# First and last stage with four batches written out and no barriers between them, last stage's scores in one fp32r pass, recurrent stage's first value split six steps ahead

### What is the reference?

```python
def reference(...):
    x = _L0_xattn_ref(x, ctx_2048, mask, ...)      # GQA attention, out projection, residual, layer norm
    x = _L1_xattn_ref(x, ctx_2048, 0, ...)         # recurrence: s = k v + w * s over 512 tokens, then a gated FFN
    x = _L2_xattn_ref(x, ctx_2048, ...)            # the same with other weights
    x = _L3_xattn_ref(ctx_2048, x, key_mask, ...)  # attention of x over [ctx, x], out projection, rmsnorm, MLP
    return x

def _L3_xattn_ref(x, latents, attention_mask, ...):
    residual = latents
    h = jnp.concatenate([x, latents], axis=1)
    q = (latents @ q_w + q_b).reshape(b, k_len, NH, DH)
    kv = (h @ kv_w + kv_b).reshape(b, p + k_len, NH, DH, 2)
    kmat, v = (kv[..., 0], kv[..., 1])
    attn = jnp.einsum('bkhd,bnhd->bhkn', q, kmat) / DH
    attn = softmax(jnp.where(full_mask[:, None, None, :], attn, -jnp.inf), axis=-1)
    attn_out = jnp.einsum('bhkn,bnhd->bkhd', attn, v).reshape(b, k_len, H)
    attn_out = attn_out @ out_w + out_b + residual
    out = rmsnorm(attn_out, postnorm_w)
    out = _gelu(out @ mlp_w1 + mlp_b1) @ mlp_w2 + mlp_b2
    return out + residual
```

### Which lines change?

The hardware loops of the first and last stage become four batches written out one after the other, with semaphore counts that run on and no barrier or clearing between them. Loads for the next batch are waited for by their consumer. In the first stage the layer norm of a batch moves behind the projections of the next one, and its store with it. In the last stage queries and keys are split in two fp32r parts and not three bf16 ones, each head's score is one contraction of 96 rows and not two, the stack is fetched by six transfers a head from GpSimd's queue and not twelve from SyncE's, and loading at the start is waited for in pieces. In the recurrent stage the first split of an item moves to six steps before the item.

```diff
--- before.py
+++ after.py
-        self.k3_parts = nc.dram_tensor("k3_parts", (3, C, NK), BF16, kind="Internal").ap()
+        self.q3_parts = nc.dram_tensor("q3_parts", (2, C, L), F32, kind="Internal").ap()
+        self.k3_parts = nc.dram_tensor("k3_parts", (2, C, NK), F32, kind="Internal").ap()
...
-        def sp(b, following):
-            sp_.dma_start(xin[:, :, :], t["x"][b]).then_inc(sem["x_loaded"], 16)
+        def store_x(b):
+            for m in range(LT):
+                sp_.wait_ge(sem["x_ready"], b * LT + m + 1)
+                sp_.dma_start(xs[b, :, m, :], xin[:, m, :]).then_inc(sem["x_stored"], 16)
+
+        def sp(b):
             for i, m in enumerate(TILES):
-                slot = i % 2
+                I = b * NTILE + i
+                slot = I % 2
...
-                sp_.wait_ge(sem["parts_ready"], 3 * i + 3)
+                if b and i == 0:
+                    sp_.wait_ge(sem["scores_mm"], b * NT)
...
                     sp_.dma_start(stack[s * HD:(s + 1) * HD, heads, :],
                                   dst[n].rearrange("(h i) l -> i h l", i=HD)).then_inc(stacked, 16)
-            sp_.wait_ge(sem["proj_mm"], 5)
-            sp_.dma_start(xT[:, :, :], t["xT"][following]).then_inc(sem["xT_loaded"], 16)
-            sp_.wait_ge(sem["proj_mm"], 6)
-            sp_.dma_start(cT[:, :, :], t["cT"][following]).then_inc(sem["cT_loaded"], 16)
-            sp_.wait_ge(sem["z_ready"], NT)
-            sp_.dma_start(mask[:, :, :], t["mask"][following]).then_inc(sem["mask_loaded"], 16)
-            for m in range(LT):
-                sp_.wait_ge(sem["x_ready"], m + 1)
-                sp_.dma_start(xs[b, :, m, :], xin[:, m, :]).then_inc(sem["x_stored"], 16)
-            sp_.wait_ge(sem["xT_loaded"], 16)
-            sp_.wait_ge(sem["cT_loaded"], 16)
-            sp_.wait_ge(sem["mask_loaded"], 16)
-            sp_.wait_ge(sem["x_stored"], LT * 16)
-
-        def pe():
+            if b:
+                store_x(b - 1)
+                sp_.wait_ge(sem["x_stored"], b * LT * 16)
+            sp_.dma_start(xin[:, :, :], t["x"][b]).then_inc(sem["x_loaded"], 16)
+            if b + 1 < B:
+                sp_.wait_ge(sem["proj_mm"], b * (NTILE + 1) + NTILE + 1)
+                sp_.dma_start(xT[:, :, :], t["xT"][b + 1]).then_inc(sem["xT_loaded"], 16)
+                sp_.dma_start(cT[:, :, :], t["cT"][b + 1]).then_inc(sem["cT_loaded"], 16)
+                sp_.wait_ge(sem["z_ready"], (b + 1) * NT)
+                sp_.dma_start(mask[:, :, :], t["mask"][b + 1]).then_inc(sem["mask_loaded"], 16)
+            else:
+                store_x(b)
+                sp_.wait_ge(sem["x_stored"], B * LT * 16)
+
+        def pe(b):
+            if b:
+                pe_.wait_ge(sem["cT_loaded"], 16 * b)
+                pe_.wait_ge(sem["xT_loaded"], 16 * b)
+                pe_.wait_ge(sem["x_summed"], LT * b)
             for i, m in enumerate(TILES):
                 w, x, o = (wk, cT, 0) if m == CT else (wq, xT, m)
                 for k in range(CT):
...
+        def normalise_x(b):
             for m in range(LT):
-                dve_.wait_ge(sem["x_summed"], m + 1)
+                dve_.wait_ge(sem["x_summed"], b * LT + m + 1)
...
+            if b:
+                normalise_x(b - 1)
+            for step in range(STEPS):
...
+            if b == B - 1:
+                normalise_x(b)
...
+        def finish_x(b):
+            for m in range(LT):
+                pool_.wait_ge(sem["x_scaled"], b * LT + m + 1)
+                pool_.tensor_tensor(xin[:, m, :], xin[:, m, :], beta[:, :], ALU.add).then_inc(sem["x_ready"], 1)
...
-        with nc.Fori(0, B) as b:
-            sp(b, (b + 1) % B)
-            pe()
-            dve()
-            act()
-            pool()
-            sem.zero()
+        for b in range(B):
+            sp(b)
+            pe(b)
+            dve(b)
+            act(b)
+            pool(b)
+        sem.zero()
 
 
...
@@ -621,13 +674,14 @@
                     while any(streams):
                         ready = [s for s in streams if s and self.ready(s[0], T, streams, True)]
                         self.put(ready[0].pop(0), T)
-                    self.put(("split", item + 1, 0), T)
                 self.events.append(("spread", T // 2 + 1))
             if n % 4 == 0:
                 self.events.append(("first", T // 4))
             self.events.append(("recur", T))
-            if n % RS == RS - 6 and n // RS + 1 < CT:
-                self.put(("split", item, n // RS + 1), T)
+            if n % RS == RS - 6:
+                split = ("split", item, n // RS + 1) if n // RS < LAST else ("split", item + 1, 0)
+                if split[1] < ITEMS:
+                    self.put(split, T)
             self.group_steps(T)
             budget = min(budget + max(left, 0.0) / max(NREC - AHEAD - n, 1), MOST)
...
@@ -1416,13 +1470,12 @@
         hT = sb("l3_hT", [P, CT, NK])
         vt = sb("l3_v", [P, KT, C])
         part = sb("l3_part", [P, 4, L])
...
-        qf, rest = part[:, 0:2, :], part[:, 2:4, :]
+        qf, mi = part[:, 0:2, :], part[:, 3, :].bitcast(I32)
         fold = sb("l3_fold", [P, PD])
-        parts = sb("l3_parts", [P, 2, 3, L], BF16)
-        mi = sb("l3_mi", [P, L], I32)
+        parts = sb("l3_parts", [P, 2, 2, L], F32R)
         mb = sb("l3_mb", [P, NK])
         SR = 3
-        stack = sb("l3_stack", [P, SR, 2, L + NK], BF16)
+        stack = sb("l3_stack", [P, SR, L + NK], F32R)
...
-        st_flat = stack[:, :, :, :].rearrange("p a b c -> p (a b c)").bitcast(F32)
-        m2s = [st_flat[:, a * 2 * C:(a + 1) * 2 * C].rearrange("p (k c) -> p k c", k=2) for a in range(2)]
+        m2s = [part[:, 2 * a:2 * a + 2, :] for a in range(2)]
...
-            for dst, src in ((wq[:, :, :], t["l3_wq"]), (wv[:, :, :], t["l3_wv"]), (m1[:, :, :], t["l3_m1"]),
-                             (bv[:, :], t["l3_bv"].partition_broadcast(P)), (bo[:, :], t["l3_bo"].partition_broadcast(P)),
-                             (b2[:, :], t["l3_b2"].partition_broadcast(P)),
-                             (hT[:, :, 0:L], t["cT"][0]), (xnext, xs[0])):
-                sp_.dma_start(dst, src).then_inc(sem["weights"], 16)
-            for dst, src in ((wk[:, :, :], t["l3_wk"]), (wo[:, :, :], t["l3_wo"]), (vec[:, :], t["l3_vec"])):
-                act_.dma_start(dst, src).then_inc(sem["weights_act"], 16)
-            dve_.memset(mb[:, L:NK], 0.0).then_inc(sem["dve_step"], 1)
+            sp_.dma_start(xnext, xs[0]).then_inc(sem["xnext_loaded"], 16)
+            act_.dma_start(wk[:, :, :], t["l3_wk"]).then_inc(sem["first_loaded"], 16)
+            sp_.dma_start(hT[:, :, 0:L], t["cT"][0]).then_inc(sem["hT_loaded"], 16)
+            act_.dma_start(vec[:, :], t["l3_vec"]).then_inc(sem["first_loaded"], 16)
+            sp_.dma_start(wq[:, :, :], t["l3_wq"]).then_inc(sem["first_loaded"], 16)
+            sp_.dma_start(bv[:, :], t["l3_bv"].partition_broadcast(P)).then_inc(sem["first_loaded"], 16)
+            sp_.dma_start(wv[:, :, :], t["l3_wv"]).then_inc(sem["wv_loaded"], 16)
+            act_.dma_start(mi[:, :], t["keymask"][0].partition_broadcast(P)).then_inc(sem["keymask_loaded"], 16)
+            for dst, src in ((bo[:, :], t["l3_bo"].partition_broadcast(P)), (b2[:, :], t["l3_b2"].partition_broadcast(P)),
+                             (wo[:, :, :], t["l3_wo"]), (m1[:, :, :], t["l3_m1"])):
+                act_.dma_start(dst, src).then_inc(sem["later_loaded"], 16)
+            dve_.memset(mb[:, L:NK], 0.0).then_inc(sem["consts_ready"], 1)
             dve_.tensor_reduce(fold[:, :], ident[:, :].rearrange("p (q d) -> p d q", d=PD), axis=AX.X,
-                               op=ALU.add).then_inc(sem["dve_step"], 1)
-            sp_.wait_ge(sem["weights"], 8 * 16)
-            sp_.wait_ge(sem["weights_act"], 3 * 16)
-            sem.zero()
+                               op=ALU.add).then_inc(sem["consts_ready"], 1)
...
+        def sp(b):
+            if b:
+                sp_.wait_ge(sem["scores_mm"], b * NS)
+            for i in range(NP):
+                I = b * NP + i
+                sp_.wait_ge(sem["high_ready"], I + 1)
+                sp_.wait_ge(sem["low_ready"], I + 1)
+                sp_.dma_start(projected(i).rearrange("n p l -> p n l"),
...
+            if b:
...
-                sp_.wait_ge(sem["parts_ready"], 3 * i + 3)
-                sp_.dma_start(projected(i).rearrange("n p l -> p n l"),
-                              parts[:, i % 2, :, :]).then_inc(sem[f"parts_stored{i % 2}"], 16)
-
-            def fetch(h):
-                i, m = h % SR, h // 4
-                if h >= SR:
-                    sp_.wait_ge(sem["scores_mm"], (h - SR + 1) * LT)
-                for n in range(3 * m, 3 * m + 3):
-                    sp_.wait_ge(sem[f"parts_stored{n % 2}"], 16 * (n // 2 + 1))
-                d = slice(h * PD, (h + 1) * PD)
-                for st, (qn, kn) in enumerate((((0, 0, 0), (0, 1, 2)), ((1, 1, 2), (0, 1, 0)))):
-                    for slot in range(3):
```

(133 more changed lines are left out.)

373 lines of the change are left out of this document (220 added, 153 removed).

### Where does the old version spend its time?

How to read it: one execution, slowest core, us unless ns; L and a number is a source line. 1 busy time by engine, 2 the same in 40 slices (tenths; PEclk the granted TensorE clock), 3 DMA queues, 4 the chain that set the end, 5 groups by cost and what they waited for, 6 DMA issues and landing times. The chain is left out here.

```text
span 4745.6 us, 47591 instructions
## 1 busy us (share of the span) xinstructions
PE 3907.0 (82%) x16000; PEld 1862.3 (39%) x16000; DVE 2988.1 (63%) x4588; ACT 1521.5 (32%) x3119; POOL 1496.8 (32%) x1119
## 2 busy tenths in 40 slices
PE   6877878588787969878787976669999998998999
PEld 3443435333333333333333333224544543543453
DVE  4756757549997878888797888606603811840660
ACT  5665748311211211111111211015504612631550
POOL 1010110138666656565656665411002002001100
PEclk9988989889898979989898977789999999999999
DMA  5040313110011110101111110132112112211211
GB/s 133 14 82 28 69 38 58 73 45 18 27 45 54 53 62 20 62 26 44 45 45 53 37 53 18 45 140 77 44 65 82 51 58 81 64 55 64 75 45 64
DMA packets 115500, 262.06 MB, mean 55 GB/s; under 512 B 20512, under 2 KB 74656, under 8 KB 97696
## 3 DMA queue, kind: packets, MB, share of 16 engines
q1 hardware_dynamic: 113648, 254.24, 17.4%
q10 hardware_dynamic: 1584, 4.47, 0.3%
HBM read 215.12 MB, written 43.52 MB: 55 GB/s over the span
## 5 line engine op out<-in xcount | busy, mean ns | idle before, releaser
L1320 POOL TENSOR_TENSOR rw_S<-rw_S,rw_recept 128x512 f32<-128x512 f32 x512 | 727.3, 1428 | 601.4 <-DVE rw_S L1053 541.8
L1053 DVE TENSOR_TENSOR_SCAN rw_S<-rw_decay,rw_s,rw_kv 128x512 f32<-128x512 f32 x512 | 818.2, 1616 | 9.0
L977 PE MATMUL psum<-rw_xf,rw_w 128*128 128x512 f32 x1280 | 600.6, 619 | 11.1 <-DVE rw_xf L1163 6.4
L1815 POOL TENSOR_TENSOR l_part<-l_part,l_parts 128x512 f32<-128x512 f32 x48 | 55.4, 1154 | 1141.8 <-ACT l_parts L1767 1141.8
L435 ACT ACTIVATE l_p<-l_nz,l_nmax 128x512 f32<-128x512 f32 x512 | 365.7, 717 | 58.0 <-DVE l_nmax L371 56.7
L1784 ACT ACTIVATE l_p<-l_nz,l_nmax 128x1024 f32<-128x1024 f32 x256 | 294.7, 1151 | 247.6 <-DVE l_nmax L1707 245.8
L977 PEld LDWEIGHTS psum<-rw_xf,rw_w 128*128 128x128 f32 x1280 | 246.2, 198 | 324.1 <-issue 310.5
L277 PE MATMUL psum<-ident,l_p 128*128 128x128 f32 x2048 | 324.6, 283 | 48.0 <-ACT l_pT L427 44.2
L371 DVE CUSTOM_DVE_ANT_0 l_nz<-psum,l_mask 128x512 f32<-128x512 f32 x512 | 332.2, 685 | 41.8 <-PE psum L287 27.5
L901 PE MATMUL psum<-rw_value_parts,rw_pick 32*128 32x512 f32 x1024 | 216.7, 507 | 150.7 <-DVE rw_kv L1047 91.3
L1047 DVE TENSOR_TENSOR rw_kv<-psum,rw_key 128x1024 f32<-128x1024 f32 x256 | 312.5, 1221 | 31.0 <-PE psum L901 21.6
(11 more groups left out here) (205 smaller groups left out, 6277.5 us busy)
## 6 DMA issues: line engine op xcount, KB each, us to landing
rw_w<-in_rw_w SPq DMA_DIRECT2D x64, 1024.0 KB, 4.8
l_stack<-k_parts SPq DMA_DIRECT2D x384, 64.0 KB, 1.9
l_stack<-in_l_m SPq DMA_DIRECT2D x32, 512.0 KB, 3.5
k_parts<-l_parts SPq DMA_DIRECT2D x36, 384.0 KB, 2.5
q_parts<-l_parts SPq DMA_DIRECT2D x32, 384.0 KB, 4.1
l_qs<-q_parts SPq DMA_DIRECT2D x96, 128.0 KB, 4.4
l_stack<-q_parts SPq DMA_DIRECT2D x384, 32.0 KB, 1.8
rw_xf<-x_scratch SPq DMA_DIRECT2D x8, 1024.0 KB, 6.9
```

The source lines that it names most:

```text
L977: mm = pe_.matmul(ps, weight[:, k, m * P:(m + 1) * P], x[:, k, :], start=k == 0, stop=k == CT - 1)
L1053: dve_.tensor_tensor_scan(S[:, T % SLOTS, 1:L + 1], side["decay"][:, g, :], kvb[:, T % 2, :], s0[:, item % B, g, j:j + 1], ALU.mult, ALU.a ...
L1320: pool_.tensor_tensor(S[:, T % SLOTS, 0:L], S[:, T % SLOTS, 0:L], sides[item % 2]["recept"][:, g, :], ALU.mult).then_inc(sem["rS_ready"], 1)
```

### How fast was the old version?

| what | before |
|---|---|
| median of 3 runs | 4743.32 us (4741.09 to 4743.92) |
| the profiled execution, its own time | 4747.23 us |
| its span in the profile | 4745.6 us |
| TensorE / VectorE / ScalarE / GpSimd busy | 82% / 63% / 32% / 32% |
| mean granted TensorE clock | 0.899 |
| first stage, recurrent stage, last stage (read from the timeline) | 907, 2221, 1617 us |

### What was predicted before the run?

The prediction saw TensorE standing still across batch barriers and split waits, and busy with attention passes. Savings of 63 + 28 + 54 + 12 + 64 = 221 us gave 4523 us, range 4460 to 4600.

### Did it help?

Faster: a run takes 3.8% less time than it did.

The changed kernel takes 4561.22 us (median of 4 runs, 4560.12 to 4564.69) against 4743.62: the ratio is 0.9616, interval 0.96 to 0.9631, so 182 us less. The profiled execution spans 4559.8 us; TensorE is busy 84%, VectorE 65%, ScalarE 32%, GpSimd 36%, and the mean granted clock is 0.91.

A forecast was written before the change was run, and what follows sets the result against it.

The forecast's parts named there:

- First stage, forecast 63: First stage's three batch boundaries: without the barrier, first masked scores come about 21 us sooner at each, 63 us in all.
- Last stage, boundaries, forecast 54: Last stage between batches: the gap of about 20 us shrinks to some 3, counted as 18 each, 54 for three.
- Last stage, loading, forecast 12: Start of the last stage: the 52 us loading stretch loses about 12, since only the first weights gate it.
- Last stage, attention, forecast 64: Last stage's attention: fewer fp32r passes leave VectorE at 129.5 us; 158 falls to 142 us a batch, 64 in all.
- Recurrent stage, forecast 28: Recurrent stage: an earlier split saves 28 us, between TensorE's 56.7 us of split waits and VectorE's 21.6 us of broadcast waits.
- GpSimd's transfers: Last stage: six transfers a head, each holding GpSimd over 2.5 us, cost 80 us a batch, near 4900; slower's chance 0.04.

### Why was the prediction right in sum and where its terms were off?

The forecast was 4523 us, 221 less; measured are 4561 us, 182 less. Two terms were too large, by 31 and 18.5 us, and two too small, by 10 and 4, so the errors partly cancel; the fifth came out as forecast. The main cause of the gain is that TensorE no longer stands still between the batches of the first and last stage, and less long at the start of the last: 73.1 us of the first stage, 53.7 of the last stage's boundaries and 15.6 of its loading, 142 of the 186 us between the two profiled spans. The others are 33.4 of the last stage's attention and MLP and 9.5 of the recurrent stage.

- **First stage, forecast 63, measured 73.** The mechanism held: projections start 0.84 and not 24.84 us after the last residual add began. The forecast took the first masked scores as the point from which attention runs, and they do come 20.2 us sooner a boundary, against 21 forecast. It left out that ScalarE has all splits of a batch ahead of the first exponential. Before, that exponential came 4.4 us behind the masked scores; now the norm on VectorE falls into that wait, and the exponential comes 23.9 us sooner, which is what a boundary gained (24.0 from the last add of one batch to that of the next).
- **Mostly the drain, not the meeting.** With one barrier back between the batches, and early loads and orders kept, only 1.2 us came back in the first stage and 21.1 us over three boundaries of the last, where TensorE stands 3.3 us and restarts at a lower granted clock (0.66 in the next ten microseconds). With the norm put back ahead of the next projections, and no barrier, 12.2 us came back in the first stage, 4 a boundary. No run put back the whole chain of norm, store, barrier, clearing and loop. The trace of the kernel before divides it for the first boundary: of 24.84 us, 18.3 are norm, stores and their landing, 3.1 the clearing of 37 semaphores and the second barrier, and 3.3 the jump back of the hardware loop on TensorE's sequencer, which VectorE's did in 0.07.
- **Last stage, boundaries, forecast 54, measured 53.7.** Right, although the forecast's own figures (a gap of 20 us shrinking to 3) give 17 a boundary and it counted 18.
- **Last stage, loading, forecast 12, measured 15.6.** Right in size. The forecast's reason, that only the first weights gate the start, does not hold: the first projections wait 12.5 us for a bias that only the values need, which lands 6.8 us after the last of the weights that they read.
- **Last stage, attention, forecast 64, measured 33.** This is the term that was mis-sized. The forecast took 27 us of passes off TensorE in each batch, which leaves VectorE the busier engine with 129.5 us, and let it be busy nine tenths of the time: 142 us a batch. The same stretch took 150 us, with VectorE busy 129.7 us of it, 86%. In half a head (two of the four tiles of 128 queries) TensorE needed 4.63 us before, all of it its own work. The single fp32r pass brought that work to 3.82 us, but the half head only to 4.35. With the masking and row maximum of VectorE taken over half of the columns, the kernel takes 4506.93 us, 54.3 less in the last stage, so VectorE's masking is what held it. Leaving out one of two scores matmuls instead gained nothing (4562.3 us), and issuing each twice cost 52 us in the last stage. VectorE works in a loop with ScalarE and TensorE (masked scores, exponential, turn, copy): its own work is about 4.0 of the 4.35 us, and the rest is a wait for a turned tile, once a head. Whether VectorE's own time or its place in that loop is the limit was not separated.
- The Trainium skill warns, in "Trainium Kernel Development and Optimization", section "Performance Expectations", that matmul busy time is a poor measure of distance from the limit because matmuls are pipelined. The traces agree in that TensorE, 92.8% busy in a hundred microseconds of the changed attention, was not the limit: with one of two scores matmuls left out its share fell to 85.4% while the time stayed.
- **Recurrent stage, forecast 28, measured 9.5.** The step that failed: a wait of TensorE (56.7 us for the split) was counted at half its length. TensorE, released from the split, waits for VectorE's products instead: over the stage 91.3 us before and 136.5 after, while the wait for the split fell from 59.3 to 2.6. The early split alone made the kernel before 8.6 us faster.
- **GpSimd's transfers.** The forecast saw the strongest way to a slower kernel in GpSimd, if it were held over 2.5 us by each of the six stack transfers of a head. It takes 0.5 us for each, waits 389.6 us in the stage for scores to free the stack, and in the trace no scores matmul waited for such a transfer.

### What carries over to other kernels?

A barrier between repetitions costs mostly what is serial before and after it: look for the last matmul of one round and the first of the next, and move what lies between. The barrier itself cost 0.4 us a boundary here where TensorE had little else to do and 5 to 7 where it had to stop and restart; clearing the semaphores and the hardware loop's jump, as the trace of the kernel before shows them, took another 6 to 8. Before counting what a faster engine saves, look at the time that the next engine needs for the same unit of work, and do not count on it being busy all the time: VectorE needed 4.0 us for a half head, TensorE 3.82, and it took 4.35. A wait on TensorE changed hands here when its cause was taken away: of 57 us, 45 came back as another wait.

### What did the runs show of the hardware that was not expected?

An fp32r matmul of 512 columns in the scores is not quite as cheap as a bf16 one. Two of them take 0.55 us from the first to the next turn (3608.49 to 3609.04), and four take 1.01 us, where four bf16 ones took 0.86 (3740.35 to 3741.21 in the kernel before). Their weight loads last 192 ns (median) against 98 ns for bf16 scores and 190 for fp32 projections. The Trainium skill, "TensorE: Matmul & The Clock Gate", section "Weight-path perf modes — Fast Weight Load (FWL) and DoubleRow", says that the fast weight load is on for 128 weights of a type that is not FP32. The durations agree if fp32r counts as FP32 there, which the page doesn't say; fp32 loads themselves vary in these traces, from 140 ns in the turns to 230 in other transposes.

The 192 transfers of queries that GpSimd issues hold it 498 ns each (median), at least 489 and at most 682.

The jump back of the hardware loop takes TensorE's sequencer 3.3 to 3.8 us in each of the six places where the kernel before repeats a batch, and the other engines' 0.04 to 0.07. Where the loop ends it takes TensorE's 0.08. Why the jump back is long on TensorE alone stays open.
